# First attention: an odd-even merge sort, with the later steps inside the next batch's sort, and another slot for the local loop's head

## The diff under test

- The bitonic network is replaced by an odd-even merge sort, also of 45 steps. Where a step compares only the inner columns of a run, the outer quarters are carried over to the other buffer by one copy of ScalarE for each run length from 4 on (`copy_ends` for run 2 to 256).
- The steps behind the sort are spread: ScalarE shifts, counts, forms tau, clips; GpSimd does maximum, threshold, comparison, and, but for the last batch, the difference and the sum; VectorE keeps the scans and reciprocals, and the difference and sum of the last batch. Those of batch n run inside the sort of batch n + 1; three sort buffers take turns.
- The loops over batches are written out; all engines work straight through, and the flag is computed beside the first projections.
- The PE loop of the local layers starts at slot 130 of its fetch block in place of 160.

```diff
--- before.py
+++ after.py
-        with ExitStack() as inner:
-            sbuf = room(nc, inner)
-            absolute, all_ones = sbuf("absolute", [P, 1]), sbuf("all_ones", [P, P])
-            s = signals(nc, inner, "summed", "total", "flagged")
-            with nc.Block() as block:
-                @block.vector
-                def _(dve):
-                    nc.vector.memset(all_ones[:, :], 1.0).then_inc(s["summed"], 1)
-                    nc.vector.tensor_reduce(absolute[:, :], g.x[:, :, :].rearrange("p t d -> p (t d)"), AX.X,
-                                            ALU.add, apply_absolute_value=True).then_inc(s["summed"], 1)
-                    dve.wait_ge(s["total"], 1)
-
-                    step = Chain(dve, s["flagged"]).step
-                    step(nc.vector.tensor_scalar(flag[:, :], g.bank[0][:, 0:1], 1.0 / (T * D), 1.0, ALU.mult, ALU.is_lt))
-                    step(nc.vector.tensor_scalar(no_flag[:, :], flag[:, :], -1.0, 1.0, ALU.mult, ALU.add))
-
-                @block.tensor
-                def _(pe):
-                    pe.wait_ge(s["summed"], 2)
-                    nc.tensor.matmul(g.bank[0][:, 0:1], all_ones[:, :], absolute[:, :], start=True,
-                                     stop=True).then_inc(s["total"], 1)
-            clear(nc, s)
-        sorted_attention(nc, g, w, flag, no_flag, y)
+        sorted_attention(nc, g, w, y)
         finish(nc, g, "tokens", y)
 
 
...
+def merging_steps():
+
+    run = 1
+    while run < S:
+        apart = run
+        while apart:
+            yield run, apart
+            apart //= 2
+        run *= 2
+
+
+def sorted_attention(nc, g, w, y):
+    GROUP = 1
+    NG, GT = B // GROUP, GROUP * QT
+    RUNS = [1 << i for i in range(S.bit_length() - 1)]
+    STEPS = len(list(merging_steps()))
+    NC = len(RUNS) - 1
     with ExitStack() as stack:
         sbuf = room(nc, stack)
-        src = [sbuf(f"srt_src{u}", [P, S]) for u in range(2)]
         qT, kT = sbuf("srt_qT", [P, S]), sbuf("srt_kT", [P, S])
-        v = [sbuf(f"srt_v{u}", [P, S]) for u in range(2)]
-        scores = [sbuf(f"srt_scores{u}", [P, QT, S]) for u in range(2)]
-        buf_a, buf_b, buf_c = (sbuf(f"srt_{n}", [P, QT, S]) for n in "abc")
-        soft = sbuf("srt_soft", [P, QT, S])
+        v = [sbuf(f"srt_v{b}", [P, S]) for b in range(B)]
+        scores = sbuf("srt_scores", [P, B * QT, S])
+        turns = [sbuf(f"srt_{n}", [P, GT, S]) for n in "abc"]
+        ranked, sums, soft = (sbuf(f"srt_{n}", [P, GT, S]) for n in ("ranked", "sums", "soft"))
         ones = sbuf("srt_ones", [P, S])
         weightsT = [sbuf(f"srt_weightsT{i}", [P, S]) for i in range(2)]
...
+        def sort_buffers(n):
+
+            return turns[n % 3], turns[(n + 1) % 3]
+
+        def steps_before(n, run):
+
+            return n * STEPS + sum(1 for r, _ in merging_steps() if r < run)
+
+        def scores_of(n):
+            return scores[:, n * GT:(n + 1) * GT, :]
+
+        def subtract_tau(engine, vec, n, t):
+            engine.wait_ge(s["tau_done"], n * GT + t + 1)
+            engine.wait_ge(s["shifted"], (n + 1) * GT)
+            vec.tensor_tensor(sums[:, t, :], scores_of(n)[:, t, :], sums[:, t, :],
+                              ALU.subtract).then_inc(s["diff_done"], 1)
+
+        def add_soft(engine, vec, n, t):
+            engine.wait_ge(s["clipped"], n * GT + t + 1)
+            engine.wait_ge(s["soft_scaled"], (n + 1) * GT)
+            vec.tensor_tensor(sums[:, t, :], sums[:, t, :], soft[:, t, :], ALU.add).then_inc(s["weights_done"], 1)
 
...
+                def turn(m):
+                    pe.wait_ge(s["weights_done"], m + 1)
+                    if m > 1:
+                        pe.wait_ge(s["turned_copied"], m - 1)
+                    for k in range(QT):
+                        ins = nc.tensor.transpose(g.bank[5 + m % 2][:, k * P:(k + 1) * P],
+                                                  sums[:, m % GT, k * P:(k + 1) * P], g.ident[:, :])
+                    ins.then_inc(s["turned"], 1)
+
+                def back(n):
+                    first = n * GT
+                    turn(first)
+                    for m in range(first, first + GT):
+                        if m + 1 < first + GT:
+                            turn(m + 1)
+                        product(m // QT, m % QT)
+
+                for b in range(GROUP):
+                    front(b)
+                pe.wait_ge(s["summed"], 2)
+                nc.tensor.matmul(g.bank[7][:, 0:1], all_ones[:, :], absolute[:, :], start=True,
+                                 stop=True).then_inc(s["total"], 1)
+                pe.wait_ge(s["flagged"], 2)
+                for n in range(NG):
+                    if n + 1 < NG:
+                        for b in range((n + 1) * GROUP, (n + 2) * GROUP):
+                            front(b)
+                    if n:
+                        back(n - 1)
+                back(NG - 1)
+
+            @block.scalar
...
+                def copy_ends(n, run):
+
+                    first = steps_before(n, run)
+                    src, dst = sort_buffers(n)
+                    if (first - n * STEPS) % 2:
+                        src, dst = dst, src
+                    act.wait_ge(s["compared"], 2 * (first + 1))
+                    ends = [x[:, :, :].rearrange("p t (i e m) -> p (t i) e m", e=4, m=run // 2)[:, :, 0::3, :]
+                            for x in (src, dst)]
+                    nc.scalar.activation(ends[1], ends[0], ACT.Copy).then_inc(s["ends_copied"], 1)
+
+                def shift_ranked(n):
+                    act.wait_ge(s["max_done"], n + 1)
+                    for t in range(GT):
+                        nc.scalar.activation(ranked[:, t, :], sort_buffers(n)[0][:, t, :], ACT.Identity,
+                                             bias=minus_max[:, t:t + 1]).then_inc(s["ranked_done"], 1)
+
+                def shift_scores(n):
+                    for t in range(GT):
+                        nc.scalar.activation(scores_of(n)[:, t, :], scores_of(n)[:, t, :], ACT.Identity,
+                                             bias=minus_max[:, t:t + 1]).then_inc(s["shifted"], 1)
+
+                def exps(n):
+                    act.wait_ge(s["shifted"], (n + 1) * GT)
+                    if n:
+                        act.wait_ge(s["weights_done"], n * GT)
+                    for t in range(GT):
+                        nc.scalar.activation(soft[:, t, :], scores_of(n)[:, t, :], ACT.Exp,
+                                             accum_out=soft_sum[:, t:t + 1]).then_inc(s["soft_done"], 1)
+
+                def counts(n):
+                    for t in range(GT):
+                        act.wait_ge(s["above_done"], n * GT + t + 1)
+                        nc.scalar.activation(ranked[:, t, :], ranked[:, t, :], ACT.Copy,
+                                             accum_out=count[:, t:t + 1]).then_inc(s["counted"], 1)
+
+                def taus(n):
+                    act.wait_ge(s["inverse_done"], 2 * n + 2)
+                    act.wait_ge(s["bias_done"], n + 1)
+                    for t in range(GT):
+                        nc.scalar.activation(sums[:, t, :], sums[:, t, :], ACT.Identity, bias=bias[:, t:t + 1],
+                                             scale=inverse[:, t:t + 1]).then_inc(s["tau_done"], 1)
+
+                def scale_soft(n):
+                    act.wait_ge(s["scale_done"], n + 1)
+                    for t in range(GT):
+                        nc.scalar.activation(soft[:, t, :], soft[:, t, :], ACT.Copy,
+                                             scale=soft_scale[:, t:t + 1]).then_inc(s["soft_scaled"], 1)
+
+                def clip(n):
+                    for t in range(GT):
+                        act.wait_ge(s["diff_done"], n * GT + t + 1)
+                        nc.scalar.activation(sums[:, t, :], sums[:, t, :], ACT.Relu,
+                                             scale=flag[:, 0:1]).then_inc(s["clipped"], 1)
+
+                def back(n):
+                    for m in range(n * GT, (n + 1) * GT):
+                        act.wait_ge(s["turned"], m + 1)
+                        if m > 1:
+                            act.wait_ge(s["y_ready"], m - 1)
+                        nc.scalar.activation(weightsT[m % 2][:, :], g.bank[5 + m % 2][:, :],
+                                             ACT.Copy).then_inc(s["turned_copied"], 1)
+                        if m % QT == QT - 1:
+                            b = m // QT
+                            act.wait_ge(s["y_ready"], m + 1)
+                            nc.scalar.activation(y[:, b * QT:(b + 1) * QT, :],
+                                                 g.bank[7][:, :].rearrange("p (t d) -> p t d", t=QT),
+                                                 ACT.Copy).then_inc(s["y_copied"], 1)
+
+                for b in range(GROUP):
+                    front(b)
+                act.wait_ge(s["flagged"], 2)
+                for n in range(NG):
+                    for run in RUNS[1:]:
```

(255 more changed lines are left out.)

44 lines of the change are left out of this document (removed).

## The computation

```python
def _sparsemax(x):
    n = x.shape[-1]
    z = x - jnp.max(x, axis=-1, keepdims=True)
    sum_z = jnp.sum(z, axis=-1, keepdims=True)
    step = (sum_z - 1.0) / n
    sorted_z = -jnp.sort(-z, axis=-1)
    cumsum_z = jnp.cumsum(sorted_z, axis=-1)
    is_gt = sorted_z > step
    rng = jnp.arange(1, n + 1, dtype=jnp.int32)
    k = jnp.max(rng * is_gt, axis=-1, keepdims=True).astype(x.dtype)
    tau = (cumsum_z - 1.0 - step * k) / k
    return jnp.clip(z - tau, 0.0)
```

## Baseline

| | us |
|---|---|
| median of 3 runs | 5618.02 (5609.86 to 5620.96) |
| profiled execution, its own time | 5610.68 |
| its span | 5608.9 |
| VectorE busy, share of the span | 3392.6, 60% |
| TensorE busy, share of the span | 4257.6, 76% |

### Profiler output for the unedited kernel

How to read it: one execution, slowest core, us unless ns; L and a number is a source line. 1 busy time by engine, 2 the same in 40 slices (tenths; PEclk the granted TensorE clock), 3 DMA queues, 4 the chain that set the end, 5 groups by cost and what they waited for, 6 DMA issues and landing times. The chain is left out here.

```text
span 5608.9 us, 132968 instructions
## 1 busy us (share of the span) xinstructions
PE 4257.6 (76%) x46246; PEld 2460.3 (44%) x46246; DVE 3392.6 (60%) x6150; ACT 2617.2 (47%) x5430; POOL 1235.3 (22%) x2868
## 2 busy tenths in 40 slices
PE   1010568785857989595999477999999999999997
PEld 0000233333332222243444225766666666666665
DVE  7989443553427767434444524776676766667665
ACT  0111451453636757351112144666665656656564
POOL 0000110110210111110000033444343444344443
PEclk6555789796978989796999577999999999999998
DMA  1000000000010000000110000000000000000000
GB/s 32 0 0 0 3 3 23 3 1 3 2 35 1 1 1 1 12 2 25 31 30 22 7 1 27 23 6 26 5 9 22 5 26 5 9 23 5 26 5 11
DMA packets 46820, 66.84 MB, mean 12 GB/s; under 512 B 8628, under 2 KB 40481, under 8 KB 44978
## 3 DMA queue, kind: packets, MB, share of 16 engines
q1 hardware_dynamic: 45564, 58.16, 3.4%
q0 software_dynamic: 784, 1.80, 0.2%
HBM read 53.22 MB, written 1.05 MB: 10 GB/s over the span
## 5 line engine op out<-in xcount | busy, mean ns | idle before, releaser
L673 DVE TENSOR_REDUCE minus_max<-banks 128x1 f32<-128x512 f32 (+4 forms) x1152 | 605.7, 569 | 322.8 <-PE banks L568 316.4
L638 ACT ACTIVATE probs<-banks 128x512 f32<-128x512 f32 (+4 forms) x1152 | 581.1, 556 | 339.6 <-PE banks L606 337.0
L2655 POOL TENSOR_TENSOR loc_cos_part<-loc_cos_part,loc_sin_part 128x512 f32<-128x512 f32 x388 | 494.5, 1274 | 744.8 <-DVE loc_sin_part L3085 744.8
L2728 PE MATMUL banks<-loc_w_qkv,loc_shifted 128*128 (+1 forms) x1552 | 416.1, 414 | 83.2 <-issue 67.5
L1881 PE MATMUL banks<-identity,srt_c 128*128 128x128 f32 x64 | 12.8, 351 | 493.8 <-DVE srt_c L2009 493.8
L210 POOL TENSOR_SCALAR fin_shifted<-fin_moments 128x4 f32<-128x4 f32 x48 | 11.9, 249 | 1553.3 <-DVE fin_moments L310 1550.9
L2728 PEld LDWEIGHTS banks<-loc_w_qkv,loc_shifted 128*128 128x128 f32 x1552 | 296.4, 201 | 130.7 <-issue 86.0
L606 PE MATMUL banks<-q_stack,k_stack 64*128 64x512 bf16 (+3 forms) x1152 | 254.5, 382 | 100.4 <-DMA q_stack<-max_rows 72.4
L3118 DVE TENSOR_TENSOR loc_headsT<-banks,loc_sum_inv 128x512 f32<-128x512 f32 x192 | 132.5, 690 | 298.8 <-ACT loc_sum_inv L2990 288.1
L3082 DVE TENSOR_TENSOR loc_cos_part<-banks,loc_table 128x512 f32<-128x512 f32 x388 | 264.3, 681 | 76.2 <-ACT loc_square L2950 75.6
L1320 ACT ACTIVATE gated<-banks 128x512 f32<-128x512 f32 x168 | 100.3, 597 | 449.7 <-PE banks L1276 449.7
(11 more groups left out here) (505 smaller groups left out, 9895.8 us busy)
## 6 DMA issues: line engine op xcount, KB each, us to landing
expert_w<-in_L_ffn_pairs_dram SPq DMA_DIRECT2D x84, 192.0 KB, 2.3
loc_w_qkv<-in_L_ffn_Wqkv_dram SPq DMA_DIRECT2D x7, 1536.0 KB, 7.0
q_stack<-max_rows SPq DMA_DIRECT2D x384, 3.0 KB
loc_v_edge<-loc_v SPq DMA_DIRECT2D x192, 32.0 KB, 2.2
fixed_w<-in_L_ffn_experts_dram SPq DMA_DIRECT2D x8, 514.5 KB, 3.9
loc_pack<-in_L_ffn_pack_dram SPq DMA_DIRECT2D x6, 537.5 KB, 4.3
loc_w_o<-in_L_ffn_Wo_dram SPq DMA_DIRECT2D x6, 512.0 KB, 4.4
loc_scales<-in_L_ffn_scales_dram SPq DMA_DIRECT2D x7, 256.0 KB, 7.0
```

The lines of the kernel that those rows point to most:

```text
L638: nc.scalar.activation(probs[(a % 2) * C + k][e][0:kn, q0:S], t_bank[e][0:kn, q0:S], ACT.Exp, scale=scale).then_inc(s["exp_done"], 1)
L673: nc.vector.tensor_reduce(minus_max[:, u, e, qs[0]:qs[0] + len(qs)], view, AX.X, ALU.max, negate=True).then_inc(s["max_done"], 1)
L2655: nc.gpsimd.tensor_tensor(cos_part[:, tiles, :], cos_part[:, tiles, :], sin_part[:, tiles, :], ALU.add).then_inc(s["summed"], 1)
L2728: ins = nc.tensor.matmul(g.bank[3 * j][:, (t % 2) * QK:(t % 2 + 1) * QK], xs[:, t * P:(t + 1) * P], w_qkv[:, ds(at, QK)], start=True, stop ...
```

## Measured

The kernel now needs 1.7% less time.

| | before | after |
|---|---|---|
| median of 4 runs, us | 5617.72 (5609.86 to 5620.96) | 5522.77 (5520.56 to 5524.13) |
| ratio | | 0.9831 [0.9816, 0.9846] |
| profiled execution, its own time | 5610.68 | 5520.56 |
| its span | 5608.9 | 5518.8 |
| VectorE busy, us | 3392.6 | 3305.1 |

The kernel became 95 us faster. In the profiled executions all of it, and a little more, comes from the first attention: its end moved forward by 95.04 us. From there to the end of the span the kernel before took 5608.9 - 581.94 = 5026.96 us and the one after 5518.8 - 486.90 = 5031.90 us.

A forecast was written before the change was run, and what follows sets the result against it. VectorE was taken to set the first attention's pace, a 534 us stage. Gains of 60 (sort), 50 (later steps) and 21 (front) less 15, 5 and 2 gave 109 us, so 5510 us was predicted, range 5485 to 5542.

The forecast's parts named there:

- the network: First attention's sort: odd-even merging takes 92.9 us a batch in place of 107.9, 60 us less in four batches.
- the later steps: Behind each sort, first attention: VectorE keeps only scans and small reciprocals for three batches, taking off some 50 us.
- the delay by GpSimd: GpSimd's work, some 20 us under each of three sorts, slows VectorE's operations: a cost of 15 us.
- the wait for scores at the loop's second turn: First attention: of the 23.8 us VectorE waits for scores, 14.8 at the loop's second turn go.
- The start: Front of the first attention: about 6 us of VectorE's wait for scores go at the start.
- The waits for the copies of the ends: First attention's sorts: VectorE's waits for the copies of the ends cost 5 us.
- The chain behind the last sort: Last batch: the chain over GpSimd and ScalarE stays about as long as before, 24 us; the sum has a 2 us loss.
- The loop's new slot: Local layers' PE loop: moving its head 30 slots alters the 67.5 us idle at 23 turns by at most 10 us.
- The strongest way named to the other side: Local loop: each of 23 turns stalls 5 us more, 115 us, ending near 5624 us; chance of slower 0.03.

## Review

### Why the prediction held, and which of its terms were off

The kernel went from 5617.72 to 5522.77 us, ratio 0.9831 [0.9816, 0.9846]; 5510 us were forecast, in a range of 5485 to 5542. The cause is the first attention, which VectorE paces: it was over at 486.90 us in place of 581.94 us. Two things did it. With the bitonic network put back into the new kernel the attention ended at 540.32 us, so the network with fewer comparators is worth 53.4 us; the other 41.6 us come from taking the later steps out of VectorE's chain, from doing away with one wait for scores, and from an earlier start, less what GpSimd's help cost. The measured terms add up: 54.1 (sorts) + 66.8 (between the sorts) + 2.85 (start) - 27.65 (delay by GpSimd) - 0.25 (end) - 0.8 (two idle times) = 95.05 us. The forecast gain was 109 us, so 14 us are missing, and the delay by GpSimd, 12.65 us more than forecast, is most of that. The terms one by one:

**The network: the forecast was 60 us, it was 54.1.** The claim was that 45 steps of 9727 comparators a row take 92.9 us a batch, by a price for a column and one for a step (its own terms add up to 93.1). The first sort, which has no work of another batch in it, took 94.95 us. Of these the flag took 0.15 and an idle time of its own 0.4, so 94.4 are left; four of them are 377.6 against 431.6 us. Counting comparators was right to 2%. About 1.0 us of the missing 1.5 a batch are the shortest runs; the rest is at the waits for copies, below. From the timeline of the first sort, changed kernel:

```profile
40.42 1.10 DVE L2075 TENSOR_TENSOR srt_a<-srt_b 128x512 f32<-128x512 f32 x1
...
44.99 0.69 DVE L2075 TENSOR_TENSOR srt_a<-srt_b 128x512 f32<-128x512 f32 x1
...
46.39 1.09 DVE L2075 TENSOR_TENSOR srt_b<-srt_a 128x768 f32<-128x768 f32 x1
...
52.28 0.96 DVE L2075 TENSOR_TENSOR srt_a<-srt_b 128x768 f32<-128x768 f32 x1
```

The same 512 columns cost 1.10 us where single columns stand 16 bytes apart (runs of 2) and 0.69 us where they come in pairs (runs of 4). Columns 8 bytes apart cost nothing more: an operation of the very first step of the sort took 1.23 us for 1024 columns, as in the later steps.

**The later steps: the forecast was 50 us for them and 14.8 for the wait for scores at the loop's second turn, 64.8 together; it was 66.8.** Between the sorts VectorE spent 22.14, 36.32 and 22.12 us before; now 0.3 us in all, and 13.35 us for the scans and reciprocals inside the sorts (with the 0.15 us of the flag: 80.58 - 13.8 = 66.8). The prediction called the stage before one with hardly a gap between VectorE's instructions; the profile has a single wait of 14.5 us in it, and the prediction's own term for the second turn counts that wait. That the wait would vanish because the scores of the next batch are made during a sort was right: VectorE waits for scores once, for the first batch.

**The delay by GpSimd: the forecast was 15 us, it was 27.65; this is the term that was badly sized.** It was taken from a place where a GpSimd copy had lengthened a VectorE operation by 0.4 us (the next one by 0.3), and stretched over some 20 us of GpSimd work a batch. But the delay goes by the kind and number of GpSimd's instructions. Each of its eight operations that read two 128x512 tensors stopped VectorE for 0.94 to 1.08 us, whatever VectorE was doing (768, 896, 960 or, with the bitonic network put back, 1024 columns); each of its four comparisons of one tensor for 0.29 us (0.22 to 0.37). That is 9.2 us a batch. The waiting goes both ways: GpSimd's threshold on 128x4 took 2.23 us inside a sort and 0.20 us behind the last one, where VectorE was idle. From GpSimd's timeline in the changed kernel, a batch inside a sort and the last batch:

```profile
165.84 2.23 POOL L2024 TENSOR_SCALAR srt_threshold<-srt_sums 128x4 f32<-128x4 f32 x1 [35.06 <-DVE srt_sums L2083]
168.17 9.74 POOL L2028 TENSOR_SCALAR srt_ranked<-srt_ranked,srt_threshold 128x512 f32<-128x512 f32 x4
...
461.08 0.20 POOL L2024 TENSOR_SCALAR srt_threshold<-srt_sums 128x4 f32<-128x4 f32 x1 [5.51 <-DVE srt_sums L2083]
461.38 6.19 POOL L2028 TENSOR_SCALAR srt_ranked<-srt_ranked,srt_threshold 128x512 f32<-128x512 f32 x4
```

With the eight differences and sums given back to VectorE, the second sort fell from 108.07 to 104.54 us: VectorE does in 4.6 us what cost it 8.1 us when GpSimd did it. So this part of the spread is a loss, of some 3.5 us a batch (10.9 us in three, with 0.35 us of another idle time that went too). The Trainium skill, SBUF — State Buffer, section "Who interferes with whom", has the rule: a VectorE instruction with two inputs in SBUF contends with a GpSimd instruction that reads SBUF, and the pair of ports that the two share is an exclusive lock. For GpSimd's operations on two tensors the trace agrees: the two engines take turns, about 1.0 us of GpSimd and then one operation of VectorE. For its comparisons of one tensor the trace shows less: such an instruction lasts 1.55 us alone (6.19 us for four), and VectorE was held up for only 0.29 us by each, so a lock held for as long as the instruction runs does not fit here.

**The start: the forecast was 6 us earlier, it was 2.85.** The block for the flag and GpSimd's copy of x are gone, and the first matmul on x starts at 24.55 in place of 29.66 us. But from it to the first sort it now takes 10.95 us, 8.69 before: the eight matmuls of the first scores took 5.77 us in place of 3.79. The step missed that they now run at the slower pace that TensorE's first matmuls have in both traces (a pair for q 2.05 us, later 1.12 us). The granted clock in the profile is 1.00, the upper of its two levels (2.4 GHz), from 24 to 40 us in both kernels, so it doesn't tell the two paces apart, and what sets them stays open.

**The waits for the copies of the ends: the forecast was 5 us, it was about 3.** No copy made VectorE wait for its end: ScalarE's copies of 1.05 to 1.17 us are over before the two half-wide operations that follow the first step. But at each of the eight places of a sort where the program waits for a copy, VectorE stands idle for 0.10 to 0.11 us, and for 0.03 to 0.04 between other steps. With the bitonic network put back, without copies and waits, these places have the short gap too. That is 0.6 us a sort, 2.3 us in four, and it is part of the network's 54.1. At two of the 32 places the idle time was 0.4 us longer, 0.8 us in both; the first, in the changed kernel:

```profile
68.71 1.06 ACT L1920 ACTIVATE srt_a<-srt_b 128x1024 f32<-128x1024 f32 x1 [1.09 <-DVE srt_b L2076]
69.32 0.68 DVE L2076 TENSOR_TENSOR srt_a<-srt_b 128x512 f32<-128x512 f32 x1
70.52 0.96 DVE L2075 TENSOR_TENSOR srt_b<-srt_a 128x768 f32<-128x768 f32 x1 [0.52 <-DVE srt_a L2076]
```

The copy ended at 69.77 us, 0.75 us before VectorE went on, so it isn't what ended this wait; what did stays open.

**The last batch and the local loop.** The chain behind the last sort was put at 2 us longer and is 0.25 us longer (31.64 against 31.39 us). The loop's new slot was held to be worth less than 10 us either way, and it was: the idle time at the heads of its 23 turns rose from 67.5 to 74.6 us. Set back to slot 160 it was 68.4 us, and the rest of the kernel behind the attention 7.05 us shorter. In the kernel before, slot 130 alone brought it to 74.0 us and the kernel from 5611.49 to 5621.91 us, ratio 1.0018 [1.0008, 1.0027]. So this half of the change works against the other. The strongest way named to the other side, a stall of 5 us more in each turn, did not come: it was 0.3 us. The Trainium skill, Runtime: NRT & Kernel Launch, section "Instruction fetch mechanics", states that a taken branch whose target is not in the window of instructions at hand has to wait for it to be fetched. The idle time without a releaser at every turn's head agrees with that; that the fetch is what ends it was not measured.

### What to carry to other kernels

Before work is given from a VectorE that sets the pace to GpSimd, ask what GpSimd's instruction does to VectorE while it runs. Here an operation on two 128x512 tensors cost VectorE about 1.0 us of standstill beside a sort, and 0.6 us to do itself. For the comparisons the prices in the traces speak for the help (a batch of them took VectorE 2.29 us before, and delays it by 1.2 us now), though no run gave them back alone. What went to ScalarE lengthened no operation of VectorE; only the places where VectorE waits for its copies left gaps, 3 us in all. Price a sorting network by its comparators and its steps (1.04 ns a column, 0.27 us a step), and look whether steps occur in which single columns stand 16 bytes apart. A loop's slot is a small thing of its own: measure it alone, since here it lost 7 us unseen inside a gain of 95.

### What was unexpected of the hardware

- GpSimd's delay of a VectorE operation was a fixed 0.94 to 1.08 us per GpSimd operation on two 128x512 tensors, over VectorE operations of 768 to 1024 columns; from its comparisons of one tensor with a column it was 0.22 to 0.37 us.
- GpSimd's instructions on 4 columns took 0.19 to 0.23 us beside an idle VectorE or at the seam of two sorts, and 0.82 to 2.23 us inside a sort.
- A place where VectorE's program waits for ScalarE's copy cost 0.07 us of idle time more than one without, though the copy had ended before.
- VectorE read and wrote 512 single columns 16 bytes apart in 1.10 us, the same number in pairs in 0.69 us.
- A head of the loop 30 slots lower in its fetch block made each turn of the PE loop begin 0.3 us later, in both kernels.
